# Third layer of a four-layer graph network: the mask penalty made by ScalarE two row tiles ahead, with three row slots

**Profiler page.** How to read it: one execution, slowest core, us unless ns; L and a number is a source line. 1 busy time by engine, 2 the same in 40 slices (tenths; PEclk the granted TensorE clock), 3 DMA queues, 4 the chain that set the end, 5 groups by cost and what they waited for, 6 DMA issues and landing times.

```text
span 2232.0 us, 18282 instructions
## 1 busy us (share of the span) xinstructions
PE 1725.7 (77%) x5720; PEld 981.1 (44%) x5736; DVE 1665.3 (75%) x1241; ACT 983.3 (44%) x715; POOL 360.6 (16%) x284
## 2 busy tenths in 40 slices
PE   3987687755444445687877877899998999998998
PEld 2643343322211112476766766744444444443444
DVE  2689999898999997999999999422124999991322
ACT  1122232389999998455455555310002444430000
POOL 1011211210000000201221201230000011106771
PEclk9999889877777777788988988999998999999999
DMA  3965555433444433243433433398882000028995
GB/s 113 327 247 186 190 190 186 168 117 129 150 150 150 144 119 113 76 151 119 154 117 113 155 117 117 119 309 279 284 279 94 0 9 0 9 69 292 362 363 174
DMA packets 155225, 359.53 MB, mean 161 GB/s; under 512 B 8368, under 2 KB 13360, under 8 KB 151104
## 3 DMA queue, kind: packets, MB, share of 16 engines
q1 hardware_dynamic: 145104, 342.38, 44.9%
q0 software_dynamic: 5872, 14.75, 2.0%
q10 hardware_dynamic: 4224, 2.10, 0.3%
HBM read 352.92 MB, written 6.29 MB: 161 GB/s over the span
## 4 chain that ended last, share of the span: by engine, by line
DVE 31%; PE 30%; issue 21%; ACT 12%; POOL 4%; DVEq 1%; SPq 1%; DMA 1%; ACTq 0%; POOLq 0%
PE ps L374 24%; DVE adj_ring L1011 6%; DVE adj_ring L1014 6%; DVE work L1090 6%; DVE work_small L1009 3%; ACT work L662 3%; DVE work_small L894 3%; ACT work L666 3%; ACT work L651 2%; DVE work L1092 2%; ACT work L655 2%; POOL small L1163 1%; POOL small L1165 1%; DVE adj_ring L971 1%; PE ps L348 1%
## 5 line engine op out<-in xcount | busy, mean ns | idle before, releaser
L374 PE MATMUL ps<-adj_ring,table_a 128*128 128x512 f32 x1024 | 462.8, 609 | 8.6 <-ACT table_a L783 6.7
L374 PE MATMUL ps<-work,table_b 128*128 128x512 f32 x512 | 246.1, 641 | 226.8 <-ACT work L666 226.8
L374 PEld LDWEIGHTS ps<-adj_ring,table_a 128*128 128x128 f32 x1024 | 198.0, 197 | 247.2 <-issue 244.5
L542 PE MATMUL ps<-work 128*128 128x512 f32 x512 | 265.4, 600 | 12.2 <-ACT work L762 4.8
L374 PEld LDWEIGHTS ps<-work,table_b 128*128 128x128 f32 x512 | 104.4, 208 | 360.6 <-ACT work L666 228.4
L458 PE MATMUL ps<-ident,adj_ring 128*128 128x128 f32 x1024 | 167.5, 337 | 110.1 <-ACT adj_ring L693 105.9
L466 PE MATMUL ps<-work,table_a 128*128 128x256 f32 x1024 | 228.6, 382 | 11.2 <-ACT table_a L603 11.2
L894 DVE TENSOR_REDUCE work_small<-adj_ring 128x512 f32<-128x4096 f32 x32 | 229.9, 7205 | 1.4 <-DVE work_small L897 0.5
L374 PE MATMUL ps<-adj_ring,table_b 128*128 128x512 f32 x512 | 223.5, 593 | 1.6 <-POOL work L1191 1.6
L1163 POOL TENSOR_SCALAR small<-small 128x4 f32<-128x4 f32 x24 | 45.9, 1912 | 1093.9 <-DVE small L878 1093.9
L458 PEld LDWEIGHTS ps<-ident,adj_ring 128*128 128x128 f32 x1024 | 155.5, 178 | 126.0 <-issue 113.8
(11 more groups left out here) (154 smaller groups left out, 2095.7 us busy)
## 6 DMA issues: line engine op xcount, KB each, us to landing
adj_ring<-in_adjT SPq DMA_DIRECT2D x250, 1024.0 KB, 5.6
adj_ring<-in_adj SPq DMA_DIRECT2D x32, 2048.0 KB, 7.7
work<-in_adjT SPq DMA_DIRECT2D x3, 2048.0 KB, 13.8
work<-in_inlT SPq DMA_DIRECT2D x8, 512.0 KB, 4.0
table_plain<-h_stage POOLq DMA_DIRECT2D x8, 256.0 KB, 4.1
table_a<-table_plain POOLq DMA_DIRECT2D x1, 2048.0 KB, 13.0
table_scaled<-table_a POOLq DMA_DIRECT2D x4, 512.0 KB, 3.9
work<-table_scaled,work POOLq DMA_INDIRECT x128, 5.3
```

Source lines behind the costliest of these rows:

```text
L374: mm = nc.tensor.matmul(acc(b), G[:, CT * c + k, :], src(c, k), start=(c == 0 and k == 0 and L != 0), stop=(c == NC - 1 and k == CT - 1))
L542: nc.tensor.matmul(bank(j), z_st[u], zT[:, j * BW:(j + 1) * BW], start=True, stop=False)
```

**Old kernel.**

- median of 3 runs (lowest to highest): 2229.33 us (2227.89 to 2233.56)
- the profiled execution, time / span: 2233.69 / 2232.0 us
- granted TensorE clock, mean: 0.896 of full speed
- third layer, 882 to 1415 us: busy PE / DVE / ACT: 402.5 / 517.2 / 281.6 us of 533
- VectorE passes of one tile: L1009, L1011, L1014, L1019: 2.29, 4.49, 4.43, 4.42 us
- ScalarE exponential of one tile (L693), copy of a quarter (L702): 3.71, 1.02 us
- half a block on TensorE (L466), 32 matmuls: 7.07 us
- ScalarE's last pass of the second layer (L666) ends at: 894.82 us

**Computes.**

```python
in_fts = inlayer2 @ W1.T
f1, f2 = in_fts @ w2 + b2, in_fts @ w3 + b3
logits = adj * (f1[:, None] + f2[None, :])
bias   = -1e9 * (1 - (adj > 0))
coefs  = softmax(leaky_relu(logits, 0.01) + bias, axis=1)
x      = x + coefs @ h
```

**Change tried.** The penalty leaves VectorE: ScalarE computes `exp(21 - 2^120 * adj)` as bfloat16, which is 0 where there is an edge and exp(21) elsewhere, and VectorE subtracts it where it added the old one. Two penalty buffers lie where the fourth row slot was, so three row slots are left. ScalarE makes the penalty of tile r + 2 after the exponential of tile r and before its copies; VectorE waits for a tile's penalty before it overwrites the tile. The loops over groups are unrolled, a tile r lies in slot r % 3, and the first chunks of the fourth layer are loaded in the order 4, 5, 6, 0, 1, 7, 2, 3.

```diff
--- before.py
+++ after.py
@@ -44,7 +44,9 @@
 GB = 8
 EPS = 1e-5
 TINY = 2.0 ** -62
-BIG = 2.0 ** 30
+STEEP = 2.0 ** 120
+LNBIG = 21.0
+RS = 3
 SLOPE2 = 0.01
 SLOPE3 = 0.1
 
...
@@ -108,7 +110,7 @@
         v2_rep = [Q[:, 11104:11232], Q[:, 11232:11360]]
         dsum, dpart = E[:, 1024:1536], E[:, 1536:2048]
 
-        pen = E[:, :].bitcast(BF16)
+        pen = [A_flat[:, RS * N + h * (N // 2):RS * N + (h + 1) * (N // 2)].bitcast(BF16) for h in range(2)]
 
         b32_bc = E[:, 0:128]
 
@@ -158,6 +160,9 @@
         epi_k = epi.rearrange("p (k d) -> p k d", d=P)
         turn = [bank(3, 2).rearrange("p (t i) -> p t i", i=P), bank(5, 2).rearrange("p (t i) -> p t i", i=P)]
 
+        def row_of(r):
+            return A_flat[:, N * (r % RS):N * (r % RS + 1)]
+
         def rows(T, b):
             return T[:, bass.ds(b * BT, BT), :]
 
...
@@ -292,20 +297,22 @@
                     sp.wait_ge(y_ok, b * NC + (c + 1 - NC))
                     load_chunk(b, c)
 
-            def load_row(r, s):
-                sp.dma_start(A_flat[:, N * s:N * (s + 1)], adj_v[:, bass.ds(r, 1), :].rearrange("p t j -> p (t j)")).then_inc(row_in[s], 16)
-
-
-            for s in range(BT):
-                sp.wait_ge(y_ok, NC * (NB - 1) + 2 * s + 2)
-                load_row(s, s)
-            with sp.Fori(1, NB) as g:
-                for s in range(BT):
-                    sp.wait_ge(p_turned, g * (4 * BT) + (4 * (s + 1) - 4 * BT))
-                    load_row(g * BT + s, s)
-
-            for c in range(NC):
-                sp.wait_ge(p_turned, 4 * (NT - BT + c // 2 + 1))
+            def load_row(r):
+                sp.dma_start(row_of(r), adj_v[:, r, :]).then_inc(row_in[r % RS], 16)
+
+            for r in range(NT):
+                if r < RS:
+                    sp.wait_ge(y_ok, NC * (NB - 1) + 2 * r + 2)
+                else:
+                    sp.wait_ge(p_turned, 4 * (r - RS + 1))
+                load_row(r)
+
+            final_row = [max(r for r in range(NT) if r % RS == s) for s in range(RS)]
+            for c in (4, 5, 6, 0, 1, 7, 2, 3):
+                if c < 2 * RS:
+                    sp.wait_ge(p_turned, 4 * (final_row[c // 2] + 1))
+                else:
+                    sp.wait_ge(mx_ok, NT - 1 + c - 2 * RS)
                 load_chunk(0, c)
             with sp.Fori(1, NB) as b:
                 for c in range(NC):
@@ -447,16 +454,14 @@
             with pe.Fori(1, NB) as b:
                 stream(b, 1, Gb, kernel_part, kernel_on, epilogue1(b - 1))
 
-            def turn_weights(r, s):
+            def turn_weights(r):
                 pe.wait_ge(p_ok, r + 1)
                 for q in range(4):
-
-                    if not (isinstance(r, int) and 4 * r + q < 2):
+                    if 4 * r + q >= 2:
                         pe.wait_ge(pt_ok, r * 4 + (q - 1))
                     for t in range(8):
                         j = 8 * q + t
-                        mm = nc.tensor.transpose(turn[q % 2][:, t, :], A_flat[:, N * s + j * P:N * s + (j + 1) * P],
-                                                 ident[:, :])
+                        mm = nc.tensor.transpose(turn[q % 2][:, t, :], row_of(r)[:, j * P:(j + 1) * P], ident[:, :])
                     mm.then_inc(p_turned, 1)
 
             def half_block(g, h, part):
@@ -468,34 +473,36 @@
                 mm.then_inc(m_done, 1)
 
             def t1_attention(b):
-                pe.wait_ge(g_ok[2], b)
+                if b:
+                    pe.wait_ge(g_ok[2], b)
                 turn_result(2, b)
 
             def last_tables(b):
-                pe.wait_ge(g4_st, b)
+                if b:
+                    pe.wait_ge(g4_st, b)
                 next_table(2, b, [(epi, W31[:, :]), (epi2, W32[:, :])])
 
-            turn_weights(0, 0)
-            epilogue1(NB - 1)[1]()
-            turn_weights(1, 1)
-            pe.wait_ge(h_rows[1], NB)
-            half_block(0, 0, 0)
-            turn_weights(2, 2)
-            half_block(0, 0, 1)
-            turn_weights(3, 3)
-            half_block(0, 1, 0)
-            with pe.Fori(1, NB) as g:
-                turn_weights(g * BT, 0)
-                half_block(g - 1, 1, 1)
-                turn_weights(g * BT + 1, 1)
-                t1_attention(g - 1)
-                pe.wait_ge(acc_copied[2], g - 1)
+            for g in range(NB):
+                turn_weights(g * BT)
+                if g == 0:
+                    epilogue1(NB - 1)[1]()
+                else:
+                    half_block(g - 1, 1, 1)
+                turn_weights(g * BT + 1)
+                if g == 0:
+                    pe.wait_ge(h_rows[1], NB)
+                else:
+                    t1_attention(g - 1)
+                if g > 1:
+                    pe.wait_ge(acc_copied[2], g - 1)
                 half_block(g, 0, 0)
-                turn_weights(g * BT + 2, 2)
+                turn_weights(g * BT + 2)
                 half_block(g, 0, 1)
-                turn_rows(2, g - 1)
-                turn_weights(g * BT + 3, 3)
-                last_tables(g - 1)
+                if g:
+                    turn_rows(2, g - 1)
+                turn_weights(g * BT + 3)
+                if g:
+                    last_tables(g - 1)
                 half_block(g, 1, 0)
             half_block(NB - 1, 1, 1)
 
@@ -685,17 +692,21 @@
             kernels(NB - 1, second)
 
 
-            def weights(g, s):
-
-                r = g * BT + s
-                hold(act, (l_ok, r + 1))
-                row = A_flat[:, N * s:N * (s + 1)]
-                nc.scalar.activation(row, row, ACT.Exp, bias=nm[:, s:s + 1],
-                                     accum_out=rsum[:, bass.ds(r, 1)]).then_inc(p_ok, 1)
-
-            def copy_weights(g, s):
-                r, h = g * BT + s, s // 2
-                if not isinstance(g, int):
+            def penalty(r):
+                act.wait_ge(row_in[r % RS], 16 * (r // RS + 1))
+                if r >= 2:
+                    act.wait_ge(mx_ok, r - 1)
+                nc.scalar.activation(pen[r % 2], row_of(r), ACT.Exp, scale=-STEEP, bias=lnbig_c).then_inc(pen_ok, 1)
+
+            def weights(r):
+                act.wait_ge(l_ok, r + 1)
+                nc.scalar.activation(row_of(r), row_of(r), ACT.Exp, bias=nm[:, r % RS:r % RS + 1],
+                                     accum_out=rsum[:, r:r + 1]).then_inc(p_ok, 1)
+
+            def copy_weights(r):
+                g, s = divmod(r, BT)
+                h = s // 2
+                if g:
                     act.wait_ge(m_done, g * 4 + (2 * h - 2))
                 for q in range(4):
                     act.wait_ge(p_turned, r * 4 + (q + 1))
@@ -719,24 +730,23 @@
                 nc.scalar.activation(hs_flat, epi2, ACT.Copy).then_inc(g4_st, 1)
 
             act.wait_ge(dinv_ok, 1)
-            for s in range(BT):
-                weights(0, s)
-                copy_weights(0, s)
-                if s == 1:
+            penalty(0)
+            penalty(1)
+            for r in range(NT):
+                g, s = divmod(r, BT)
+                weights(r)
+                if r + 2 < NT:
+                    penalty(r + 2)
+                if g and s == 1:
+                    copy_result(g - 1)
+                copy_weights(r)
+                if g == 0 and s == 1:
                     normal_rows(1, NB - 1, table_a)
-            with act.Fori(1, NB) as g:
-                weights(g, 0)
-                copy_weights(g, 0)
-                weights(g, 1)
-                copy_result(g - 1)
-                copy_weights(g, 1)
-                weights(g, 2)
-                copy_weights(g, 2)
-                normal_rows2(g - 1)
-                copy_turned(2, g - 1)
-                weights(g, 3)
-                copy_weights(g, 3)
-                last_tables_out(g - 1)
+                if g and s == 2:
+                    normal_rows2(g - 1)
+                    copy_turned(2, g - 1)
+                if g and s == 3:
+                    last_tables_out(g - 1)
             copy_result(NB - 1)
             normal_rows2(NB - 1)
             copy_turned(2, NB - 1)
@@ -1001,24 +1011,21 @@
 
 
 
-            def logits(g, s):
-                r = g * BT + s
-                row = A_flat[:, N * s:N * (s + 1)]
-                dve.wait_ge(row_in[s], g * 16 + 16)
-                dve.wait_ge(mx_ok, r)
-                nc.vector.tensor_scalar(pen, row, 0.0, -BIG, ALU.is_le, ALU.mult).then_inc(pen_ok, 1)
+            def logits(r):
+                row, c = row_of(r), slice(r % RS, r % RS + 1)
+                dve.wait_ge(row_in[r % RS], 16 * (r // RS + 1))
                 dve.wait_ge(pen_ok, r + 1)
-                nc.vector.scalar_tensor_tensor(row, f2_bc[:, :], f1_col[:, bass.ds(r, 1)], row,
+                nc.vector.scalar_tensor_tensor(row, f2_bc[:, :], f1_col[:, r:r + 1], row,
                                                ALU.add, ALU.mult).then_inc(t_ok, 1)
-                hold(dve, (t_ok, r + 1))
```

(29 more changed lines are left out.)

**Forecast.** A loop through ScalarE, TensorE and the load was to bound the stage at 63.3 us a group: 27 us gained over seven groups, about 3 in the last tiles, 14 lost starting late, net 16. Forecast 2214 us, between 2194 and 2233.

**After the run.** Run time stayed within half a per cent, up by 0.38%.

The kernel takes 2239.45 us (2238.12 to 2240.03, 5 runs) after the change and 2228.97 us (2227.89 to 2233.56, 5 runs) before: ratio 1.0038, interval 1.0027 to 1.0050. It was forecast to be 15 us faster and is 10.5 us slower. The profiled executions took 2240.03 us (span 2238.3) and 2233.69 us (span 2232.0). The latter is 4.7 us above the median of the kernel before, and in it the second layer ended 5.4 us later than in the other trace (894.82 against 889.37), before the change acts. So stages are compared by their own lengths here.

A forecast was written before the change was run, and what follows sets the result against it.

The forecast's parts named there:

- the ring: Third layer: last turns 3.1 us, load 7.7, penalty 3.72 before the next tile's copies; 14.6 us a tile.
- the start: Third layer's beginning: first penalty waits for ScalarE to finish the second layer, so first logits come 14 us late.
- VectorE's new pace of 57.9 us a group: Four tiles on VectorE without mask passes, 9.2 us less than 67.1; the prediction did not expect to reach it.
- the third tile's step: Next tile's exponential stands behind a half block and turned rows: 3.1 + 8.1 + 3.7 + 3.7 = 18.6 us.
- step after tile: A group's four tile-to-tile times, summing to 63.3 us: 14.6 + 0.6 (copied result), 14.6, 18.6, 14.9 (with tables).
- strongest way to be slower: TensorE's clock falls during penalty waits: turns 1.4 us longer a tile, loop 16 us, total 2240; slower overall given 0.13.
- The tail: Last tiles of the stage, after the seven groups: about 3 us gained.

**Why the prediction was wrong.**

The measured outcome is +10.5 us where -15 was forecast. The main cause: the pass taken from VectorE (2.29 us a tile) gave nothing, because a new ring through ScalarE, TensorE and the load took VectorE's place at the same pace, 67.4 us a group against 67.2; a longer chain of GpSimd steps stands in the same place. With only the left half of each row loaded and nothing else changed, the kernel took 2201.6 us, 38 less. With the penalty moved behind the copies, out of the ring, and the GpSimd steps taken away (a constant in place of the power), it took 2184.0, 55 less. The late first penalty added 13.6 us at the start with nothing to pay for it.

**That VectorE's new pace of 57.9 us a group would not be reached: right.** With both limits taken away the groups fell to 59.5 us.

**The steps that failed: the lengths of the ring's steps and of the third tile's step.** The prediction added up 63.3 us a group, 27 us of gain over seven groups; measured were 67.4 and -1.7 us. From the copies of one tile to those of the next, the average of groups two to seven against the forecast is:

| step after tile | forecast | kernel after | without GpSimd's steps |
|---|---|---|---|
| first | 15.2 | 15.6 | 15.3 |
| second | 14.6 | 16.0 | 15.8 |
| third | 18.6 | 20.4 | 18.8 |
| fourth | 14.9 | 15.0 | 16.3 |

**The ring (tile r + 3 is loaded when tile r is turned, its penalty follows the load, and the copies of tile r + 1 follow the penalty): right in kind, too short.** It took the last 16 turns of a tile at 2.01 us everywhere. In the second tile of every group they took 2.9 to 3.7 us, 3.3 on average, which is the size of that step's miss of 1.4. Over all tiles the excess is 15 us in six groups, an estimate of 2.5 a group at most, since not every slow turn need be waited for. The granted clock in these turns was 0.50 to 0.67. The prediction named this as its strongest way to be slower, turns 1.4 us longer a tile and 2240 us in all. That number was nearly met, in part by luck: half of the tiles had slow turns, and the rest came from a wait that it did not name. The mean granted clock between 950 and 1400 us, 0.89 in both kernels, doesn't speak against it: before the change slow turns cost nothing. No run isolates the clock.

**The third tile's step: a wait was missing.** The prediction let ScalarE wait only for the half block on TensorE, 18.6 us from copies to copies, and never asked what GpSimd's four small steps (the reciprocal deviation) would do without the mask pass. They went from 11.3 to 17.7 us, because they are held up by VectorE passes of 4.4 us with two inputs, and ScalarE's queue stood behind them: 20.4 us. Without them the step was 18.8, the number forecast. But with them removed alone the kernel took 2229.3 us, 10.2 less, and in its trace the first group, where TensorE had stood 12.0 us for the same four steps (11.2 before the change), fell by 8.8 us and the six others by 0.8 each. The fourth step gave most of the gain back, because its turns were slower. So this missing wait is the smaller part of the miss: without it a group still took 66.6 us and not 63.3.

**The tail and the start: right.** Last tiles 2.9 us less (3 forecast). The first exponential was forecast 14 us late and was 13.6. When VectorE made the first two penalties, it started 13.8 us earlier and the median fell by 7.6 us to 2231.9, with single runs between 2224 and 2240; the start's full share is not settled.

**Moving work off the loop in another way did not cure it.** With the penalty moved behind the copies, which takes it out of the ring, the kernel took 2237.6 us: the exponentials of third and fourth tile lay 24.1 us apart, by GpSimd, and the next penalty came late. With four row slots and one penalty buffer it took 2241.0 us, held by GpSimd and by a penalty in the same place. The limits hide each other: 1.9 us (within the noise) and 10.2 us alone, 55.4 together. But they are not equal: halving the load, with the GpSimd steps left in, gave 38 us. How much of the 55 is TensorE's clock, 0.95 there against 0.89, is not told apart.

**What to carry to other kernels.**

When an engine that sets the pace gets lighter, work out the length of every loop that passes through the other engines' in-order queues, and of every chain of small steps, as it will be after the change and not as it was. Give work that was off the critical path the durations that it shows at its slowest, as soon as it joins the loop. An edit that gives little alone may open what another limit hides; try them removed together before either is called harmless. And work moved to an engine that is still busy with the stage before starts late: let the idle engine do the first tiles.

**What the runs showed of the hardware.**

Four dependent GpSimd steps on 128 x 4 elements cost 11.3 us beside VectorE's old sequence and 17.7 us beside the new one. With no VectorE pass beside them, after the third layer, the same four take 2.05 us (timeline of the kernel after):

```profile
1458.67 0.22 POOL L1168 TENSOR_SCALAR small<-small 128x4 f32<-128x4 f32 x1 [17.36 <-DVE small L888]
1458.97 1.04 POOL L1170 TENSOR_TENSOR small<-small,columns 128x4 f32<-128x4 f32 x1
1460.08 0.20 POOL L1172 TENSOR_TENSOR small<-small 128x4 f32<-128x4 f32 x1
1460.48 0.24 POOL L1174 TENSOR_SCALAR small<-small 128x4 f32<-128x4 f32 x1 [0.20 <-POOL small L1172]
```

A step of 0.22 us alone ends with the pass: 1207.26 + 4.24 = 1211.50 beside a pass that ends at 1206.96 + 4.45 = 1211.41. The step of 1.04 us alone (L1170) started 0.13 us after a pass did and ended 0.9 us after its end. The Trainium skill, page "SBUF — State Buffer", section "SBUF: two separate sides", states that VectorE and GpSimd share a port pair under an exclusive lock, held for the full instruction, and counts among the holders a VectorE operation "in a 2-port perf mode" and, when the GpSimd operation reads SBUF, one "with two SBUF inputs". The trace agrees: small GpSimd steps last 3.6 to 5.2 us beside the two-input passes. It also shows one that did not wait: before the change the second step took its 1.04 us though a two-input pass had started 0.02 us earlier. The mask pass, with one tensor input, also held the first step until its end (2.05 us), so what it gave was a shorter wait; the trace does not name its mode.

TensorE's turns follow the granted clock: 16 of them took 2.01 us in a stretch at 1.00 (1236.31 to 1238.30 us, the kernel after) and 3.67 at 0.50 (1267.49 to 1271.16), the levels of 2.4 and 1.2 GHz. TensorE had stood 0.83 us before the first stretch and 3.48 before the second.
